# The edge messages of a graph network: identity products in place of half the transposes, no unread products, one wait per gather group

**Trace summary.** The page is one execution under the profiler, slowest core; times in us unless marked ns, Lnnn a source line. Parts: engine busy times, 40 slices in busy tenths (PEclk is TensorE's granted clock), DMA queues, the critical chain, the costliest instruction groups (busy, mean ns, idle before and its releaser), DMA issues. The chain is left out here.

```text
span 3165.0 us, 51293 instructions
## 1 busy us (share of the span) xinstructions
PE 2398.3 (76%) x14692; PEld 1849.4 (58%) x14692; DVE 1987.4 (63%) x4496; ACT 1495.4 (47%) x3063; POOL 1997.0 (63%) x1899
## 2 busy tenths in 40 slices
PE   1678894888886477886778888444869999996886
PEld 1455663666665344654678777434655666664775
DVE  6764444777776574443677777473437888886344
ACT  0133443777776343443455555342434555553444
POOL 5467886777777677886777777573017777774000
PEclk9975557999999575655899999756879999997898
DMA  9959996777766458999798888564826666662753
GB/s 296 243 213 400 388 394 209 205 206 200 206 199 164 93 107 334 397 371 315 229 282 274 280 278 276 159 139 148 241 81 180 192 193 194 194 193 82 264 189 115
DMA packets 510327, 721.75 MB, mean 228 GB/s; under 512 B 123693, under 2 KB 393716, under 8 KB 484192
## 3 DMA queue, kind: packets, MB, share of 16 engines
q1 hardware_dynamic: 223840, 427.67, 39.2%
q0 software_dynamic: 107568, 158.76, 20.5%
q10 hardware_dynamic: 178656, 132.04, 13.1%
HBM read 334.61 MB, written 383.69 MB: 227 GB/s over the span
## 5 line engine op out<-in xcount | busy, mean ns | idle before, releaser
L1728 POOL DMA_INDIRECT att_rows<-table,kvrow x784 | 745.6, 951 | 263.7 <-issue 233.6
L2395 POOL DMA_INDIRECT msg_rows<-rows,msg_src x392 | 384.1, 980 | 259.3 <-DMA msg_src<-in_src_pt 140.1
L1464 POOL DMA_INDIRECT matrix<-count,place x294 | 460.8, 1567 | 89.5 <-issue 89.5
L1751 PE MATMUL att_pq<-wide,att_near 128*128 x1568 | 338.6, 299 | 184.4 <-DVE att_prod L1976 97.7
L1530 DVE COPY tab_part<-tab_bank 128x512 f32<-128x512 f32 x400 | 257.5, 686 | 315.6 <-DMA table<-tab_part 270.0
L1751 PEld LDWEIGHTS att_pq<-wide,att_near 128*128 128x128 f32 x1568 | 249.9, 200 | 214.9 <-issue 212.7
L1577 PE MATMUL tab_bank<-wk,tab_kv 32*128 32x256 f32 x1600 | 335.2, 638 | 44.4 <-DVE tab_part L1530 42.8
L1549 ACT ACTIVATE tab_part<-tab_bank 128x512 f32<-128x512 f32 x400 | 217.1, 594 | 286.7 <-DMA table<-tab_part 251.2
L1753 PE MATMUL att_pq<-wide,att_far 128*128 x1568 | 318.2, 286 | 0.0
L1577 PE MATMUL tab_bank<-wv,tab_kv 32*128 32x256 f32 x1600 | 306.2, 573 | 0.0
L1976 DVE TENSOR_TENSOR att_prod<-att_rows,att_pq 128x512 f32<-128x512 f32 x196 | 134.3, 685 | 222.7 <-DMA att_rows<-table,kvrow 222.1
(11 more groups left out here) (465 smaller groups left out, 5510.6 us busy)
## 6 DMA issues: line engine op xcount, KB each, us to landing
table<-tab_part SPq DMA_DIRECT2D x200, 1024.0 KB
att_sums<-att_out ACTq DMA_DIRECT2D x98, 528.0 KB
gcn_cells<-matrix SPq DMA_DIRECT2D x50, 808.0 KB
att_sums<-att_out ACTq DMA_DIRECT2D x98, 272.0 KB
att_message<-in_ea_rows SPq DMA_DIRECT2D x98, 256.0 KB
msg_hidden<-hidden SPq DMA_DIRECT2D x196, 128.0 KB
sums<-msg_out ACTq DMA_DIRECT2D x98, 256.0 KB
nb_cells<-matrix SPq DMA_DIRECT2D x25, 808.0 KB
```

The costliest lines, as they stand in the source:

```text
L1464: nc.gpsimd.indirect_dma_start(D.matrix, place, K.count[:, col:col + 1], None, compute_op=ALU.add).then_inc(added[b % BLOCKS], 16)
L1728: nc.gpsimd.indirect_dma_start(rows[g % RR][:, j, :], None, D.table, bass.IndirectOffsetOnAxis(ap=K.kvrow[:, t:t + 1], axis=0)).then_inc(r ...
L1751: nc.tensor.matmul(pq[g % 2][:, j * P:(j + 1) * P], near[g % RE][:, j, :], queries[:, bass.ds(window[j], 1), :].rearrange("p t d -> p (t d ...
L2395: nc.gpsimd.indirect_dma_start(rows[g % RR][:, j, :], None, D.rows, bass.IndirectOffsetOnAxis(ap=src[:, t:t + 1], axis=0)).then_inc(rows_i ...
```

**Timings so far.**

| what | value |
|---|---|
| median of 3 runs | 3175.02 us (3174.38 to 3177.94) |
| span of the profiled execution | 3165.0 us |
| its instructions | 51293 |
| TensorE matmul busy | 2398.3 us (76%) |
| TensorE weight load busy | 1849.4 us (58%) |
| VectorE busy | 1987.4 us (63%) |
| ScalarE busy | 1495.4 us (47%) |
| GpSimd busy | 1997.0 us (63%) |
| gathers of `messages`, first and last start | 2361.3 us, 2863.7 us |

**Task.**

```python
s = node_feats[:, :MUL]                                  # MUL = 32
v = node_feats[:, MUL:].reshape(num_nodes, MUL, 3)
s = s @ W_up_s * inv
v = jnp.einsum('nui,uw->nwi', v, W_up_v) * inv
h = jax.nn.silu(edge_feats @ A1 + b1)
h = jax.nn.silu(h @ A2 + b2)
tpw = h @ A3
w0, w1, w2, w3 = jnp.split(tpw, 4, axis=1)
ss = s[sender]
vs = v[sender]
y_s, y_v = edge_attrs[:, :1], edge_attrs[:, 1:4]
out_s0 = ss * y_s * w0
out_s3 = jnp.einsum('eui,ei->eu', vs, y_v) / R3 * w3
out_v1 = ss[:, :, None] * y_v[:, None, :] * w1[:, :, None]
out_v2 = vs * y_s[:, :, None] * w2[:, :, None]
mji = jnp.concatenate([out_s0, out_s3, out_v1.reshape(E, 3 * MUL), out_v2.reshape(E, 3 * MUL)], axis=1)
message = jax.ops.segment_sum(mji, receiver, num_segments=num_nodes) / 10.0
```

**Patch.** Three edits are made in `messages`. GpSimd waits once a group for `turned`, the count of copies that TensorE has turned (two in each group), where it waited for `dimmed` and `scaled`. The four `idle` products of each group go. Of the two copies that are turned in each group, the second (VectorE's) is turned by a plain product with the identity; the first stays a transpose.

```diff
-        idle = s.ps("idle")
...
             for g in range(G):
                 if g >= RR:
-                    pool.wait_ge(dimmed, g - RR + 1)
-                    pool.wait_ge(scaled, g - RR + 1)
+                    pool.wait_ge(turned, 2 * (g - RR + 1))
...
                     for j in range(J):
-                        last = nc.tensor.transpose(pu[n][:, j * P:(j + 1) * P], sc[g % 2][n][:, j, :], K.ident[:, :])
+                        own, at = sc[g % 2][n][:, j, :], pu[n][:, j * P:(j + 1) * P]
+                        if n == 0:
+                            last = nc.tensor.transpose(at, own, K.ident[:, :])
+                        else:
+                            last = nc.tensor.matmul(at, own, K.ident[:, :], start=True, stop=True)
                     last.then_inc(turned, 1)
...
             for g in range(G):
-
-                for j in range(J):
-                    nc.tensor.matmul(idle[:, j * P:(j + 1) * P], K.ident[:, :], K.all_ones[:, :], start=True, stop=True)
                 for n, free in enumerate((added, graded)):
```

**After the run.** Run time stayed within half a per cent, up by 0.33%.

The changed kernel takes 3186.13 us (median of 5 runs, 3178.66 to 3190.96) where the kernel before takes 3175.02 us (median of 5, 3173.62 to 3177.94). The ratio is 1.0033, with a 95% interval of 1.0021 to 1.0045. The profiled execution is the fastest of the five, 3178.66 us, with a span of 3176.5 us.

What follows compares the result with a forecast made beforehand. The prediction took GpSimd's gathers to bound messages. Only the second wait counted, 90 x 0.12 = 10.8 us, and TensorE's net 0.5 us a group brought nothing: 3175.0 - 10.8 = 3164.2 us, taken as 3164, range 3157 to 3175 us.

Steps and rivals of the forecast that it cites:

- who sets the pace: In messages, GpSimd sets the pace with gathers 0.30 us of issue apart, 5.13 us a group; the other engines keep up.
- the price of the second wait: At GpSimd's gathers in messages, the second wait costs 0.12 us in 90 of 98 groups; removing it saves 10.8 us.
- The unread products' removal: On TensorE in messages, removes 1.06 us a group against 0.5 us added; the net 0.5 us brings nothing, being off the path.
- The granted clock: On TensorE in messages, now 1.00; with some 10% idle, at most short dips, hidden by the row buffers.
- the rival in which it falls to half for long stretches: TensorE's clock halves in messages, a tenth of 98 groups lengthen by 4 us, time 3203 us; chance of slower 0.11.
- The late semaphore: In messages, the new semaphore comes a little later than the old two; eight buffers at 5.01 us each hide that.

**Why the prediction was wrong.**

**The main cause.** The change took out the four products of each group that nothing reads, and these had made TensorE the slowest engine of `messages`, at 5.13 us a group, and so kept the order of events steady. Without them GpSimd sets the pace, VectorE's work follows the arriving rows, and VectorE's scan, whose two streamed inputs lie in SBUF, runs for longer into the starts of the gathers. The excess of a gather is its time above 0.946 us, which it takes when nothing lengthens it. A gather that starts under the running scan has an excess of what is left of the scan less 0.19 us. In the two profiles the excess of the 392 gathers grows from 13.5 to 29.5 us, and the stretch from the first to the last gather from 502.4 to 518.6 us; the tail behind the last gather gives 3.8 us back. Two runs show the two halves of it, each beside runs of the kernel before. Taking the unread products out of the kernel before, with nothing else, made it slower by 0.58% (0.44 to 0.71%). The changed kernel with the scan's sums kept in PSUM, so that only one streamed input is left in SBUF, ran 12.6 us under the kernel before (ratio 0.9960, 0.9948 to 0.9973), where the change as it stands costs 11.1 us. In all six profiles every gather of over 1.0 us, 484 in all, starts under the scan or under VectorE's scaling product, which also reads two inputs in SBUF. Why the meetings grow longer once GpSimd sets the pace is argued from the waits (VectorE's scaling product waits 30.9 us for gathered rows in a window of 480 us, and 3.6 us before) and was not tested by itself.

**The step that failed first: who sets the pace.** The prediction put the change at 10.8 us faster. It took GpSimd for the engine that sets the pace, since its gathers followed one another with 0.30 us of issue between them, and took TensorE to be off the path, since ScalarE was often waiting for gathered rows; so the removal of the unread products was to bring nothing. Both rows are true and neither shows it. With the second of the two turned copies made by products in the kernel before, and nothing else, the kernel took 44.5 us more: 98 groups of an estimated 0.45 us of added TensorE work (four more passes, spaced 0.11 us apart) make 44 us, so all of it went into the end time. The row that told it was read and set aside: the window of messages in which TensorE was busy 100.00 of 100.00 us. Since busy ends are modelled that row alone was no proof, but the timeline agreed, as from 2380 to 2880 us it shows no idle time ahead of any run of matmuls. ScalarE's wait of 175.9 us for rows, in a window of 480 us, does not speak against it: GpSimd was held in step by TensorE, and its rows came no sooner.

**The step that failed second: the price of the second wait.** The prediction took the 0.12 us by which one gather of each group was longer (1.07 against 0.95 us) for the cost of a second semaphore, since gathers in attention, with one semaphore, took 0.94 us. With the single wait alone the kernel took 1.0003 times the time before (0.9994 to 1.0012), and one gather of each group still took 1.07 us. The forecast gain of 10.8 us was the whole sum, and this term of it was zero. The trace of before held the hint: the prediction called the long gather the first of its group, behind the wait, but it is the second in 91 of the 94 groups that have one. Attention differed in more than its number of semaphores.

**What held.** The unread products' removal was put at more than the products add (by the spacing of TensorE's runs it is 0.90 against 0.45 us a group), and TensorE indeed fell to 91.59 of 100 us busy. The granted clock stayed at 1.00 in that window, as forecast, and the rival in which it falls to half for long stretches did not come about. From 2380 to 2480 us it was 0.96 after and 0.99 before. The loss does not need this: from 2480 to 2860 us, at 1.00 in both kernels, the gathers' excess still grows from 9.7 to 18.3 us. Whether the clock plays a part in the other 7 us was not tested. The late semaphore cost no visible wait.

**Where the right sum would have started.** TensorE's timeline before shows what the unread products (`msg_idle`) hold:

```profile
2597.83 1.06 PE L2431 MATMUL msg_idle<-all_ones,ident 128*128 128x128 f32 x8
...
2602.96 1.06 PE L2431 MATMUL msg_idle<-all_ones,ident 128*128 128x128 f32 x8
2603.86 1.88 PE L2436 MATMUL msg_pm<-msg_prod,down 128*128 128x512 f32 x4
```

A group takes 2602.96 - 2597.83 = 5.13 us. The eight passes of the unread products take 2603.86 - 2602.96 = 0.90 us of it, or 0.11 us each; the prediction's 1.06 us is their busy time, which overlaps the next matmuls. Less 0.90 us, and plus 0.45 us for four more passes, TensorE's group is an estimate of 4.68 us, under the 5.01 us of four gathers that nothing lengthens (0.946 us and 0.30 us of issue each). So GpSimd becomes the limit and at most 0.12 us a group can be won; the changed kernel with the sums in PSUM, at 5.07 us a group, won about half of that in the groups. Some time is won in the tail as well: from the last gather to the last scan the three kernels without unread products take 15.6 to 17.0 us, the three with them 20.1 to 23.2 us. Whether the scan then meets the gathers decides the sign, and the timelines of before showed that it can: a gather's excess equalled the scan's remaining run less 0.19 us.

**What the Trainium skill has beside it.** The Trainium skill, "SBUF — State Buffer", section "Who interferes with whom", says that VectorE and GpSimd share one pair of SBUF ports, and that a VectorE instruction with two SBUF inputs contends with a GpSimd instruction that reads SBUF. Its section "SBUF: two separate sides" says that the one of the two that starts first gets the pair for the whole instruction, while the other fully blocks. The runs agree for VectorE coming first: with one of the scan's inputs in PSUM, 89 gathers started under a running scan without a stall. They show no such block for the gather coming first: in the changed kernel 85 scans started inside a running gather and lasted 1.21 to 1.28 us, where the other 13 lasted 1.27 to 1.30 us. There the measurement decides. The Trainium skill, same page, section "Who interferes with whom", also names a probe in which a VectorE `tensor_tensor` did not stall a DMA; here such a product with two inputs in SBUF did stall indirect gathers, which took up to 1.46 us in the run with the sums in PSUM, and the measurement decides.

**What to carry to other kernels.**

Before pricing a change, ask of each engine what the time would do if that engine had more work: an engine without gaps may be the pace even where another one never seems to wait, because a stall like that of these gathers is counted as busy time: the gathers grew from 0.95 to up to 1.93 us, and the 0.30 us between them stayed. Work that nothing reads can still hold an order of events in place, so its removal can change which instructions of two engines meet, and not only how much work there is. Where GpSimd's gathers set the pace, look at which VectorE instructions read two tensors from SBUF, and try one of these in PSUM; here that turned a loss of 11.1 us into a gain of 12.6 us.

**What the runs showed of the hardware.**

An indirect gather on GpSimd that starts while VectorE runs an instruction with two inputs in SBUF is longer by what is left of that instruction less a fixed 0.19 us for the scan (0.189 us on average, with a spread of 0.006 us, over 93 gathers of the kernel with the products alone) and 0.12 us for the scaling product (0.125 us over the 19 of the kernel with the sums in PSUM). With one input in PSUM there was no such stall: in the kernel before, 181 gathers started under VectorE's weighting products, which read PSUM and SBUF, with over 0.22 us of them to run, and their excess sums to 0.3 us. The longest stalled gathers took 1.90 to 1.93 us in three of the kernels, twice the 0.946 us of one that nothing lengthens. Of eleven gathers that started within 0.08 us behind the start of a scan with both inputs in SBUF, ten took 0.94 or 0.95 us and one 1.90 us. A scan that starts after the gather has started does not lengthen it: in the changed kernel 82 gathers saw a scan start 0.05 to 0.6 us behind them and were longer by 0.001 us on average, and the scans kept their 1.27 us.

Such a stall holds two engines in step. In the kernels in which TensorE sets the pace, the scan comes round more slowly than four gathers at 5.01 us, and each round pushes a gather back by about the difference: 0.12 us at 5.13 us a group in the kernel before, 0.59 us at 5.59 us in the kernel with the products alone, in over 90 of the 98 groups of each.
